# The front of a state-space layer: the projection W_x between the tiles of the in-projection, and the other sequence's layer norm and first feed-forward tile moved between them

**Profile.** The page is one execution under the profiler, slowest core; times in us unless marked ns, Lnnn a source line. Parts: engine busy times, 40 slices in busy tenths (PEclk is TensorE's granted clock), DMA queues, the critical chain, the costliest instruction groups (busy, mean ns, idle before and its releaser), DMA issues.

```text
span 2777.5 us, 38541 instructions
## 1 busy us (share of the span) xinstructions
PE 2432.5 (88%) x13208; PEld 1909.9 (69%) x13208; DVE 1980.0 (71%) x3091; ACT 1518.4 (55%) x3250; POOL 945.8 (34%) x862
## 2 busy tenths in 40 slices
PE   6998989679988859899898799998799998988677
PEld 4344367568887748788677688877578886866566
DVE  4746833589897559989543777874778885389995
ACT  1653630388874167886211656563466665488941
POOL 3021156000023300004565457573556764531110
PEclk8998999789999869999999999999899999999888
DMA  6343256031221131211232112121111211210000
GB/s 219 61 123 92 51 189 209 16 107 54 92 61 31 31 107 61 84 58 38 65 88 84 31 43 58 46 58 53 39 39 50 58 46 46 76 39 24 12 1 31
DMA packets 104121, 185.47 MB, mean 67 GB/s; under 512 B 10649, under 2 KB 19481, under 8 KB 103801
## 3 DMA queue, kind: packets, MB, share of 16 engines
q1 hardware_dynamic: 103928, 183.01, 22.4%
HBM read 151.58 MB, written 31.00 MB: 66 GB/s over the span
## 4 chain that ended last, share of the span: by engine, by line
PE 55%; DVE 21%; ACT 7%; issue 6%; POOL 1%; DVEq 0%; ACTq 0%; POOLq 0%
PE ps L730 48%; PE ps L744 6%; DVE m L1835 1%; DVE k_low L2024 1%; DVE f_lo L1597 1%; DVE m L1809 1%; DVE tables L2024 1%; ACT m L1406 1%; DVE m_front L1756 1%; PE ps L891 1%; DVE k_rows L2031 1%; ACT m L1385 1%; DVE f_hi L1596 1%; DVE k_rows L2034 1%; ACT tables L1375 1%
## 5 line engine op out<-in xcount | busy, mean ns | idle before, releaser
L668 POOL TENSOR_SCALAR w_hi<-w_in 128x512 fp32r<-128x512 f32 x346 | 251.2, 726 | 1305.6 <-DMA w_in<-units 657.3
L669 POOL TENSOR_TENSOR w_lo<-w_in,w_hi 128x512 fp32r<-128x512 f32 x346 | 475.6, 1375 | 28.9
L730 PE MATMUL ps<-hT_hi,w_lo 128*128 128x512 f32 x864 | 362.3, 419 | 29.1 <-issue 7.7
L730 PE MATMUL ps<-hT_hi,w_hi 128*128 128x512 f32 x864 | 345.3, 400 | 0.0
L730 PE MATMUL ps<-hT_lo,w_hi 128*128 128x512 f32 x864 | 344.5, 399 | 0.0
L1835 DVE TENSOR_TENSOR_SCAN m<-m,m 128x1028 f32<-128x1028 f32 x128 | 302.8, 2365 | 11.6 <-ACT m L1406 3.8
L730 PEld LDWEIGHTS ps<-m,tables 128*128 128x128 f32 x2048 | 251.3, 195 | 22.9 <-issue 6.5
L730 PE MATMUL ps<-m,tables 128*128 128x128 f32 x2048 | 254.7, 278 | 7.0 <-ACT tables L1375 6.9
L1406 ACT ACTIVATE m<-m_rows,negA 128x256 f32<-128x256 f32 x512 | 217.4, 502 | 3.4 <-DVE m_rows L1786 3.0
L730 PEld LDWEIGHTS ps<-hT_hi,w_lo 128*128 128x128 f32 x864 | 167.6, 194 | 68.2 <-issue 20.2
L730 PE MATMUL ps<-g,g 128*128 128x128 f32 (+3 forms) x704 | 173.7, 395 | 36.1 <-ACT g L1460 14.3
(11 more groups left out here) (266 smaller groups left out, 5371.9 us busy)
## 6 DMA issues: line engine op xcount, KB each, us to landing
w_in<-units SPq DMA_DIRECT2D x357, 256.0 KB, 2.7
w_hi<-halves_scratch SPq DMA_DIRECT2D x62, 256.0 KB, 3.5
w_lo<-halves_scratch SPq DMA_DIRECT2D x62, 256.0 KB, 4.2
stack_scratch<-a SPq DMA_DIRECT2D x48, 256.0 KB
a<-stack_scratch SPq DMA_DIRECT2D x64, 192.0 KB, 4.5
m<-bc_scratch SPq DMA_DIRECT2D x16, 512.0 KB, 5.6
halves_scratch<-w_hi SPq DMA_DIRECT2D x31, 256.0 KB, 3.3
halves_scratch<-w_lo SPq DMA_DIRECT2D x31, 256.0 KB, 3.5
```

What stands on the lines that cost most here:

```text
L668: c["did"](nc.gpsimd.tensor_scalar(w_hi[:, r], w, 1.0, 1.0, ALU.mult, ALU.mult), s["unit_hi"])
L669: c["did"](nc.gpsimd.tensor_tensor(w_lo[:, r], w, w_hi[:, r].bitcast(F32), ALU.subtract), s["unit_split"])
L730: ins = T.matmul(out, lhsT, rhs, start=start, stop=stop)
```

**Timings so far.**

| | us |
|---|---|
| median of three runs | 2789.16 (2783.9 to 2801.69) |
| the profiled execution: its own time | 2779.35 |
| its span | 2777.5 |
| PE busy | 2432.5 (88%), mean granted clock 0.941 |
| DVE busy | 1980.0 (71%) |
| ACT busy | 1518.4 (55%) |
| POOL busy | 945.8 (34%) |

**Computes.**

```python
x = x + attention(layernorm(x))
x = x + ffn(layernorm(x))
x = x + ssm(layernorm(x))        # the layer that this change is about
x = x + ffn(layernorm(x))
x = x + gqa(layernorm(x))        # the output rows of its last heads are touched too
...
```

```python
proj = h @ W_in.T                      # 512 -> 2048
x, gate = proj[..., :1024], proj[..., 1024:]
xc = conv_b                            # causal convolution of 4 taps along time
for j in range(4):
    xc = xc + conv_w[:, j] * xpad[:, j:j + L, :]
x = silu(xc)
ssm = x @ W_x.T                        # 1024 -> 64
ts, Bm, Cm = rms(ssm[..., :32]), rms(ssm[..., 32:48]), rms(ssm[..., 48:])
dt = softplus(ts @ W_dt.T + b_dt)
# scan over time of states (1024 x 16), then y = y + x * D, y * silu(gate), @ W_out.T
```

**Patch.** Four edits.

1. `mproj` becomes one item for each tile, and the W_x matmuls of tile i - 2 (`ssm_part`) follow the projection of tile i on PE. `mssm` holds only the last two parts. All parts add into bank 6.
2. The first tap of the convolution moves from DVE to ACT (an Identity with scale and bias from the padded row, ahead of the semaphore m_pad); ACT's Silu of tile i - 1 follows it.
3. In the second front, `front(1)`, the other sequence's `ln_rows(0)` stands behind tile 1, `ln_turn(0)` behind tile 4, and `fgate(0, 0)`, `fproj(0, 0)` behind tile 7, ahead of `mssm`; `fmul(0, 0)` stands behind `mturn`. All of them stood behind `mturn`.
4. `out_rows` of the last head group uses bank 3 and bank 7 in turn.

```diff
@@ schedule
     def front(b):
-        return [("mproj", b), ("mssm", b), ("mturn", b)]
+        return [("mproj", b, i) for i in range(DT)] + [("mssm", b), ("mturn", b)]
...
-    s += front(1) + ln(0) + flat(ffn(0)[:3]) + scan(1)
+    s += front(1)[:2] + [("ln_rows", 0)] + front(1)[2:5] + [("ln_turn", 0)] + front(1)[5:DT]
+    s += flat(ffn(0)[:2]) + front(1)[DT:] + flat(ffn(0)[2:3]) + scan(1)
@@ PE
-            def mproj(b):
-                for i in range(DT):
-                    project(claim(4 + i % 2, s["m_pad"]), ("mx", i), b, s["m_proj"])
+            def mproj(b, i):
+                project(claim(4 + i % 2, s["m_pad"]), ("mx", i), b, s["m_proj"])
+                if i >= 2:
+                    ssm_part(b, i - 2)
+
+            def ssm_part(b, i):
+                if i == 0:
+                    if b == 0:
+                        pe.wait_ge(s["small_in"], 16)
+                    claim(6, s["m_ssm_kept"])
+                need(s["m_silu"])
+                for t in range(TT):
+                    mm(ps[:, 6, t * 64:(t + 1) * 64], m_xs[:, i, t * P:(t + 1) * P], col("W_x", i * 64, (i + 1) * 64),
+                       (t, i) == (0, 0), (t, i) == (TT - 1, DT - 1), s["m_ssm"] if (t, i) == (TT - 1, DT - 1) else None)
 
             def mssm(b):
-                need(s["m_silu"], DT)
...
+                ssm_part(b, DT - 2)
+                ssm_part(b, DT - 1)
@@ PE, gqa, and DVE's add likewise
-                    o = claim(3, s["x_added"])
+                    o = claim(7 if g == G_KV - 1 and t % 2 else 3, s["x_added"])
@@ ACT
+            def conv_silu(i):
+                need(s["m_conv"])
+                did(A(m_xs[:, i], m_acc[:, i % 2], ACT.Silu), s["m_silu"])
+
+            def mproj(b, i):
+                if i == 0:
+                    need(s["m_pad_zero"])
+                need(s["m_proj"])
+                reuse("m_pad", s["m_conv"], 2)
+                did(A(m_pad[:, i % 2, K_CONV - 1:K_CONV - 1 + L], ps[:, 4 + i % 2], ACT.Copy))
+                did(A(m_acc[:, i % 2], m_pad[:, i % 2, 0:L], ACT.Identity, bias=col("conv_b", i, i + 1),
+                      scale=col("conv_w", i * K_CONV, i * K_CONV + 1)), s["m_pad"])
+                if i:
+                    conv_silu(i - 1)
 
             def mssm(b):
+                conv_silu(DT - 1)
                 need(s["m_rms_in"])
@@ DVE
-                    did(V.tensor_scalar(acc, m_pad[:, i % 2, 0:L], w[0], col("conv_b", i, i + 1), ALU.mult, ALU.add))
```

More of the change, by code:

```diff
@@ L173, in item_units @@
     if kind == "mproj":
-        return [("mx", i) for i in range(DT)]
+        return [("mx", item[2])]
     if kind == "mback":
@@ L931, in fdown @@
                 down(("fd", k), k, FK - 1, s["f_split"], s["f_acc"])
-            def mproj(b):
-                for i in range(DT):
-                    project(claim(4 + i % 2, s["m_pad"]), ("mx", i), b, s["m_proj"])
-            def mssm(b):
-                need(s["m_silu"], DT)
[L940 to L946, removed]
+            def mproj(b, i):
[11 more added lines that the diff above has]
+                       (t, i) == (0, 0), (t, i) == (TT - 1, DT - 1), s["m_ssm"] if (t, i) == (TT - 1, DT - 1) else None)
+            def mssm(b):
+                ssm_part(b, DT - 2)
+                ssm_part(b, DT - 1)
             def mturn(b):
@@ L1744, in fmul_tanh, with mproj @@
                 did(V.scalar_tensor_tensor(f_lo[:, k % 2], f_s[:, :], 0.5, f_hi[:, k % 2].bitcast(F32), ALU.mult, ALU.subtract), s["f_split"])
[L1746 to L1753, removed]
-                    did(V.tensor_scalar(acc, m_pad[:, i % 2, 0:L], w[0], col("conv_b", i, i + 1), ALU.mult, ALU.add))
-                    for j in range(1, K_CONV):
-                        did(V.scalar_tensor_tensor(acc, m_pad[:, i % 2, j:j + L], w[j], acc, ALU.mult, ALU.add),
-                            s["m_conv"] if j == K_CONV - 1 else None)
+            def mproj(b, i):
+                if i == 0:
+                    did(V.memset(m_pad[:, :, 0:K_CONV - 1], 0.0), s["m_pad_zero"])
+                need(s["m_pad"])
+                acc = m_acc[:, i % 2]
+                w = [col("conv_w", i * K_CONV + j, i * K_CONV + j + 1) for j in range(K_CONV)]
+                for j in range(1, K_CONV):
+                    did(V.scalar_tensor_tensor(acc, m_pad[:, i % 2, j:j + L], w[j], acc, ALU.mult, ALU.add),
+                        s["m_conv"] if j == K_CONV - 1 else None)
             def mssm(b):
@@ L1923, in values_low, with add @@
                     go(V.tensor_tensor(g_a_lo[:, h % G_KEEP], ps[:, 6], g_a_hi[:, h % G_KEEP].bitcast(F32), ALU.subtract), s["g_lo"])
-                def add(t):
+                def add(t, bank=3):
                     need(s["g_out"])
-                    add_rows(b, t, 3)
+                    add_rows(b, t, bank)
                 def maxima_1():
@@ L1993, in gqa @@
                 for t in range(TT):
-                    add(t)
+                    add(t, 7 if t % 2 else 3)
             def lora_h(b, n):
```

**Outcome.** Faster: a run takes 1.2% less time than it did.

| us | before | after |
|---|---|---|
| median of four runs | 2790.11 (2783.9 to 2801.69) | 2755.88 (2749.14 to 2759.82) |
| the profiled execution | 2779.35 | 2759.82 |

The ratio is 0.9884, with a 95% interval of 0.9853 to 0.9915: 1.2% faster, 34 us by the medians. The forecast was 2757.

The account below looks back on a forecast made before the run. TensorE was taken as the main bound (busy 88% of the span, 55% of the chain), VectorE as pacing the first front. Gains of 8.2 + 17.2 + 6.6 = 32.0 us from 2789.2 gave 2757, range 2744 to 2778.

Parts of the forecast that it names:

- The first front: Front of sequence 0, 502 to 560 us: copy of W_x's result at 533.7 instead of 542.3, gain 8.2 us (7.9 to 8.7).
- W_x at full clock: Both fronts: a W_x part takes 0.98 us among projection tiles, against 1.74 at half clock.
- TensorE as the pace: First front: TensorE sets 3.72 us a tile (2.74 + 0.98), above VectorE's 2.36 and ScalarE's 1.9.
- signs of being wrong: W_x parts at 1.7, clock staying at 0.50, TensorE waiting at more than one part, or the scan stretching.
- The second front: Front of sequence 1, 930 to 1012 us: time steps end at 986.6 instead of 1003.75, gain 17.2 us.
- The stall: Second front, behind tile 3: TensorE idle 6 us for a Silu queued behind ScalarE's square root; part 1 at 948.9.
- late next: Second front, behind W_x: the bias addition is late, 1.8 us behind the turned rows.
- The last head group: Ends of both grouped-query attentions: row tiles 2.74 instead of 3.84 us apart, six distances, gain 6.6 us.
- (a): Both fronts: W_x parts at half clock's price though the projection is at full; gain 22.9, time 2766, chance 0.17.
- (b): Granted clock stays at 0.50 through both fronts: slower by 8.6 us, time 2798, chance 0.05.
- (c): Second front: the stall behind the square root is longer, 3 to 6 us more, time 2762, chance 0.13.
- (d): Part 7, transposes and time steps at full clock, shorter idle time: 3 to 5 us more won, time 2753, chance 0.10.

Follow-up runs that it names:

- e9: The changed kernel again, unaltered, beside more runs of the kernel before: median 2761.55 us against 2791.31, ratio 0.9897.
- e6: The changed kernel with the first convolution tap back on VectorE: median 2760.73 us, ratio 0.9912 to the kernel before.
- e7: The changed kernel with the second front's four bias additions behind the last convolution on VectorE: median 2756.62 us, ratio 0.9899 to the kernel before.
- e4: The changed kernel with all eight W_x parts behind the projection tiles (second front: behind gate and up): median 2752.23 us, ratio 0.9872 to the kernel before.
- e5: The changed kernel with the other sequence's row norm ahead of projection tile 0 of the second front: median 2756.15 us, ratio 0.9900 to the kernel before.
- e1: The kernel before with only W_x inside the projection and the first tap on ScalarE, old schedule and banks: median 2775.88 us, ratio 0.9952.
- e8: The changed kernel with W_x behind the tiles, the row norm first and the bias additions early, together: median 2746.77 us, ratio 0.9867 to the kernel before.

**Why the prediction was right.**

**The first front.** The gain was put at 8.2 and is 8.17 in the profile after, 7.0 in e9, where the last part ran at half rate; the range of 7.9 to 8.7 was too narrow at that end. Its own sum gives 8.7 with the last part at full clock and 7.9 at half, so like for like the tail came out 0.5 to 0.9 us longer, and that 8.2 and 8.17 lie so close is luck. The other steps held: W_x at full clock was bounded at 0.98 a part by the scan's rows and taken there, and a part adds 3.67 - 2.75 = 0.92. TensorE as the pace held. The errors are small and in the tail: the tap, taken as 0.65 and measured as 0.82, and the stretch from the start of part 7 to the copy, taken as 1.0 and measured as 1.22 (after) and 2.07 (e9, half rate). What the prediction did not say is that edit 2 has no share (e6), though its own numbers said so: 2.94 a tile on VectorE is under 3.72.

One of its signs of being wrong did show: TensorE waits at more than one part, 0.52 us at part 0 and 1.41 and 1.39 at parts 6 and 7. The sum had let part 6 fit in without a wait. Part 6 does run before the last Silu is there, so the wait costs no time by itself; it matters only where the last part then ran at half rate.

**The second front.** The gain was put at 17.2 and is 15.55. The stall was named at its place, behind tile 3, with its cause; its length was put at 6 and is 6.58. The missing 1.6 us come from three places. Beside GpSimd's splits, which no row of before had shown next to a tap, six taps took 6.30 us instead of 4.7, 1.6 more where 1.0 was taken (the bound was 2); with the tap's 0.82 that made part 1 0.7 later. Then 1.5 us had been set for a start at half clock, and it lasted from 958.76 to 964.5, where a part and nine of a tile's 12 matmuls ran at half rate: some 2.9, which is 1.4 more. Against that, seven parts at 0.92 instead of 0.98 and the 16 transposes at 1.67 instead of 1.97 saved 0.7, so from part 1 to the copy 27.6 us passed instead of 26.8. The last 0.15 lie behind the copy. What was called late next, the bias additions, was put at 1.8 and is 1.97 (e7).

**The last head group.** 6.6 was forecast, 6.3 is there: the distance became 2.80, not 2.74, and was 3.85.

**The sum.** 8.2 + 15.55 + 6.3 = 30 us by stages, 32 forecast, 34 by the first medians, 30 by e9's and 29 by e9's ratio. That 2757 and 2755.88 lie so close owes something to chance. Between the two profiled executions the stages give 30.0, the low-rank stage (column D) 4.9 more and the attention of sequence 0 takes 18.2 back: 16.7 of the 19.5 us measured. The other 2.8 are not placed.

**The rivals.** (a), W_x parts at half price: fell, 0.92 each, save the one behind the stall and, in some executions, the last. (b), half clock through both fronts: fell, the granted clock is 1.00 from 527 to 546 and 0.96 from 963 to 982 us. It was rightly priced as unlikely by the scan's rows, but the reason against it can now be given: the clock had been lost in the idle time ahead of W_x. (c), a longer stall: part 1 came 0.7 us later, not 3 to 6. (d), the rest at full clock and a shorter stall: part 7 of the first front did run at full clock in after (1.10 us), but the stall was longer and the time steps took 2.04 us, as at half clock before; as a whole it fell.

Faster by over 1% was given 0.57, and the point is 1.2% with an interval on both sides of 1%; the second measurement of the same kernel gives 1.0%.

**What to carry to other kernels.**

Price a moved matmul at the clock of its new place. About half of W_x's 13.9 us was the half clock, not work, and much of what the edit won came from closing the gap ahead of it. Putting it where its inputs are ready and TensorE has just run without waits did at least as well here as interleaving (e4), and enough work should be left for the tail to cover the last tile's chain.

When another sequence's work is put into a pipeline, look at the engine that does the least of it. The norm cost ScalarE one square root of 0.3 us, but ScalarE walks through its list in order: a wait of 5.5 us and two table loads held back the Silu that TensorE's next part waited for. Ahead of the first tile the same norm cost 4 us less (e5).

A few microseconds in a kernel whose runs spread over 18 are found in stages between two marks of the trace, not in medians.

**What the runs showed of the hardware.**

**The same instructions ran at either level of TensorE's clock.** The 64 instructions of W_x ran for 13.91 us at 0.50 after an idle time of 5.59, and for 7.25 us at 1.00 behind dense tiles (e4). After the stall of 6.58 us in the profile after, a part and most of a projection tile ran at half rate, until 964.5. Waits of 1.41 and 1.39 us with a part of 1.10 between them were followed by a part of 1.97 in e1 and by one of 1.10 in after. In the low-rank stage no long wait stands ahead of the change: the four us before it were busy for 3.46 us at 0.98 in before (1926 to 1930) and for 3.47 at 1.00 in after (1916 to 1920), with one wait of 0.45 us in each. Then a stretch of it in before:

```profile
1930.00:1939.00 9.00, 9.00 (x35) 8.23 (x35) 2.82 (x12) 0.00 (x0) 4.85 (x5) 0.50 0.37 117
```

and in after, in the same stage, 47 instructions in 7 us where before had 35 in 9:

```profile
1920.00:1927.00 7.00, 7.00 (x47) 6.31 (x47) 3.52 (x11) 0.60 (x1) 5.21 (x6) 1.00 0.46 118
```

It costs 4.9 us, and e9, the same kernel as after, shows it again (40.3 us). What decides it is open. The Trainium skill, "TensorE: Matmul & The Clock Gate", Part 1, has sustained activity release the clock; the stretch of before, busy for 9.00 of 9.00 us at 0.50, does not agree.

**The attention of sequence 0 varies by 23 us between executions.** The same instructions took from 196.5 us (e8) to 219.7 us (e7) in twelve profiles, and in the two of the changed kernel 218.6 (after) and 208.6 (e9). The runs of one kernel spread by 18 us (before, four runs) to 36 (before, beside e9). The granted clock in the stretch from 43 to 100 us was 0.82 in before and 0.62 in after, and mostly goes with it, but not always: 0.76 stands with 199 (e1) and 210 (e6), 0.59 with 208 (e5), 0.63 with 220 (e7). What decides it stays open; no experiment here was made for it.
